# A graph layer on one core: the share of node one-hots that ScalarE makes, and two chunks moved from the scattered to the shared columns

## The chip, the cores and the metric

The kernel runs on one core of a Trainium2 chip. The metric is device time in microseconds (us) of one execution. Where this text says "chunk", it means 2,048 edges.

## What is computed

200,000 edges, sorted by receiver `dst`, carry 64 features each; 6,250 nodes carry 64 features each. The features of the edges are summed by receiver and by sender, put beside the node's own, and go through two dense layers; the result is added to `x` and normalised:

```python
in_agg = jax.ops.segment_sum(edge_feat, receivers, num_segments=N_NODES)
out_agg = jax.ops.segment_sum(edge_feat, senders, num_segments=N_NODES)
to_updater = jnp.concatenate([in_agg, out_agg, node_feat], axis=1)
h = jax.nn.relu(to_updater @ W1 + b1)
x = _layernorm(x + h @ W2 + b2)
```

The receivers are sorted, so that their sums (`in_agg`) need only a window of 64 nodes at a time; the senders (`src`) are not, and their sums (`out_agg`) are made in the two ways below. The work around the change is on this unsorted side.

## The kernel before, in words

The edges are 98 chunks of 128 partitions x 16 columns. Each fp32 feature is split into three bf16 parts (`split_hi`, `split_mid`, `split_lo`), so that products on TensorE stay exact. For the sorted side every chunk makes a one-hot of its window (L1258) and 48 small matmuls (`sum_windows`, L1631).

For the unsorted side a column of 128 edges is treated in one of two ways.

- **Scattered.** TensorE first adds up the rows of a column that have the same node (`payload_quad`, four columns at a time: the nodes are spread over the partitions, L1638; VectorE compares, `same`, L1335; TensorE multiplies, L1717 and L1719; ScalarE evicts the payload, L867 and L868). GpSimd then adds each column into one of four tables in HBM by an indirect DMA (L755), one instruction a column.
- **Shared.** Twelve of a chunk's 16 columns are compacted into two "slot tiles" for every one of 11 node pairs (a pair is 2 x 286 nodes) by one-hot matmuls (`to_slot`, L1269; L1655), evicted by ScalarE (L850) and stored in HBM. Later all slot tiles of a node pair are loaded again (`load_part`, L607 and L610, 8 parts a pair into a ring of 4 buffers), and each tile of 128 slots is summed into its pair's nodes: one one-hot of 128 x 286 says which node a slot belongs to (`to_node`), and six matmuls of 64 rows x 286 columns (`sum_tiles`, L1679) add it up in PSUM.

The program has five stages, each written out by hand in the queue of every engine: a preamble that ranks the nodes of all shared columns (`ranks`, in two batches); 4 early chunks, scattered whole; `SHARE_CHUNKS` sharing chunks in a loop of pairs, each with 4 columns scattered and 12 shared; `SUMS` summing chunks, scattered whole (the last with 12 columns), between whose pieces the slot tiles are summed; and the dense layers at the end.

A summing chunk has four quarters. In each, four columns are prepared for the scatter (spread, compare, multiply, evict) and then some slot tiles are summed: `unit_tiles` gives 12 tiles (`LEAD`) to each of the first three quarters and the rest to the last. `SUM_FROM` deals the tiles out to the chunks: 20 to the first, `TILES` (one node pair) to the last, and the others share what is left evenly. TensorE takes the tiles in order, two at a time; a one-hot has one of `OH_BUFS` = 24 buffers, which is free again when the tile 24 before it has been summed.

Who makes the one-hot of a tile is decided by its number:

```python
def by_scalar(n):
    return n % ROUND >= BY_VECTOR
```

With `BY_SCALAR` = 1, that is the last of every `ROUND` tiles. VectorE makes one with one instruction (L1308), for even tiles from `iota_h`, for odd ones from `iota_rows`, rows of 26 of 28. ScalarE needs two (`to_far`, L908, the distance, and `from_far`, L916, one less the distance, cut off at zero), does them two tiles at a time and works 12 tiles ahead of VectorE's place in the program (`tiles_to_nodes`, L919). In its queue stand, in the same order, the evictions of the payload, the splits of the next chunk and, at the end of a node pair, the eviction of the sums (`flush`, L938).

## Time and profile before

| | us |
|---|---|
| median of 3 runs (lowest to highest) | 1377.75 (1377.25 to 1380.58) |
| the profiled execution's own time | 1377.55 |
| its span, first to last instruction | 1375.7 |
| busy in the span: TensorE, VectorE, GpSimd, ScalarE | 1145.0, 1224.7, 1093.8, 987.9 |

In the profile PE is TensorE's matmuls and PEld its weight loads, DVE is VectorE, ACT ScalarE, POOL GpSimd, and SP the queue that issues the loads and stores. A busy share over the whole span mixes stages with different limits, so the rows further down are taken by stage. Idle time of an engine is put down to what ended it; "issue" is idle time in which the engine waited for nothing that the profile shows.

### The profile page before, as it was taken

What the parts mean: (1) busy time and instruction counts of PE and PEld (TensorE: products, weight loads), DVE (VectorE), ACT (ScalarE), POOL (GpSimd) and SP (SyncE); (2) the same over time, 40 slices, a digit from 0 to 9 for tenths busy, and PEclk for the clock granted to TensorE, in tenths of its full rate; (3) what the DMA queues carried; (4) which work ended last, traced back from release to release, by engine and by line L of the source; (5) the groups of instructions that cost most, each with busy time, mean ns of one, the idle gap of its engine ahead of it and who ended that gap; (6) DMA issues with size and microseconds to landing.
All of it is one profiled execution on the core that took longest, in us unless ns stands there. A gap on an engine that the chain in (4) does not pass through costs nothing.

```text
span 1375.7 us, 63667 instructions
## 1 busy us (share of the span) xinstructions
PE 1145.0 (83%) x23123; PEld 962.7 (70%) x23123; DVE 1224.7 (89%) x3629; ACT 987.9 (72%) x2259; POOL 1093.8 (80%) x663
## 2 busy tenths in 40 slices
PE   2666688888888888888888878888888888898896
PEld 2546477788778877887777766777767677777543
DVE  6656679999999999999999989899999899998586
ACT  6233689999999999999899976666666666666342
POOL 3878888888888888888888888888888888888433
PEclk9985899999999999999999999999999999999898
DMA  9332489999999999999999998889888888888441
GB/s 302 45 43 16 64 173 215 222 212 216 215 220 212 217 216 223 212 214 215 231 241 244 249 220 214 207 202 228 215 223 207 224 205 207 200 206 202 107 128 44
DMA packets 262842, 263.29 MB, mean 191 GB/s; under 512 B 106099, under 2 KB 223956, under 8 KB 262486
## 3 DMA queue, kind: packets, MB, share of 16 engines
q1 hardware_dynamic: 170152, 231.66, 54.9%
q0 software_dynamic: 92384, 28.77, 27.2%
q8 instruction: 114, 1.87, 0.5%
q10 hardware_dynamic: 144, 0.60, 0.2%
q14 instruction: 48, 0.39, 0.1%
HBM read 146.98 MB, written 113.96 MB: 190 GB/s over the span
## 4 chain that ended last, share of the span: by engine, by line
PE 36%; DMA 22%; issue 19%; POOL 12%; DVE 8%; ACT 2%; SPq 1%; DVEq 0%; POOLq 0%; ACTq 0%
PE psum L1679 20%; DMA out_tables<-payload,target 18%; POOL out_tables L755 11%; PE psum L1655 3%; DVE to_node L1308 3%; DMA feat<-in_edge_attr 2%; PE psum L1631 2%; PE psum L1851 1%; PE psum L1638 1%; PE psum L1842 1%; DMA slots_in<-slot_tiles 1%; PE psum L1719 1%; DVE same L1335 1%; PE psum L1701 1%; PE psum L1863 1%
## 5 line engine op out<-in xcount | busy, mean ns | idle before, releaser
L755 POOL DMA_INDIRECT out_tables<-payload,target x628 | 1060.4, 1688 | 212.1 <-issue 164.8
L1655 PE MATMUL psum<-parts,to_slot 128*128 128x194 bf16 x4836 | 466.0, 248 | 20.3 <-ACT slots_out L850 13.3
L1655 PEld LDWEIGHTS psum<-parts,to_slot 128*128 128x128 bf16 x4836 | 403.0, 98 | 51.1 <-ACT slots_out L850 37.8
L850 ACT ACTIVATE slots_out<-psum 128x388 bf16<-128x388 f32 x936 | 386.4, 474 | 50.3 <-PE psum L1655 36.8
L1679 PE MATMUL psum<-to_node,slots_in 64*64 64x286 bf16 x10296 | 350.2, 283 | 58.1 <-issue 52.4
L1679 PEld LDWEIGHTS psum<-to_node,slots_in 64*64 64x64 bf16 x10296 | 299.9, 106 | 97.0 <-issue 73.4
L1269 DVE TENSOR_SCALAR to_slot<-iota_h,slot 128x640 bf16<-128x640 f16 x936 | 329.5, 399 | 13.6 <-PE psum L1655 9.1
L1308 DVE TENSOR_SCALAR to_node<-iota_h,slot_rel 128x286 bf16<-128x286 f16 x858 | 245.5, 308 | 1.3 <-PE psum L1679 1.1
L1308 DVE TENSOR_SCALAR to_node<-iota_rows,slot_rel 128x286 bf16<-128x286 f16 x572 | 192.6, 337 | 0.0
L916 ACT ACTIVATE to_node<-apart 128x286 bf16<-128x286 bf16 x286 | 117.7, 435 | 68.1 <-PE psum L1679 66.8
L867 ACT ACTIVATE payload<-psum 128x256 f32<-128x256 f32 x157 | 59.2, 377 | 122.4 <-PE psum L1719 114.8
L908 ACT ACTIVATE apart<-iota_h,slot_rel 128x286 bf16<-128x286 f16 x286 | 137.3, 525 | 11.6 <-DVE slot_rel L1280 10.3
L1717 PE MATMUL psum<-parts,same 128*128 128x65 bf16 x628 | 81.2, 200 | 66.1 <-DVE same L1335 60.7
L1717 PEld LDWEIGHTS psum<-parts,same 128*128 128x128 bf16 x628 | 61.5, 101 | 90.8 <-issue 80.9
L1234 DVE TENSOR_TENSOR parts<-rest,parts 128x1024 bf16<-128x1024 f32 x98 | 118.7, 1212 | 1.5 <-ACT parts L839 1.5
L1229 DVE TENSOR_TENSOR rest<-feat,parts 128x1024 f32<-128x1024 f32 x98 | 118.6, 1210 | 0.7 <-ACT parts L829 0.7
L1335 DVE TENSOR_TENSOR same<-psum,cols_code 128x512 bf16<-128x512 f32 x157 | 107.9, 687 | 11.7 <-PE psum L1638 4.0
L829 ACT ACTIVATE parts<-feat 128x1024 bf16<-128x1024 f32 x98 | 105.1, 1072 | 12.3 <-issue 6.5
L839 ACT ACTIVATE parts<-rest 128x1024 bf16<-128x1024 f32 x98 | 104.2, 1063 | 6.9 <-DVE rest L1229 6.8
L1631 PE MATMUL psum<-onehot,parts 128*64 128x64 bf16 x4704 | 102.3, 200 | 1.0 <-issue 1.0
L1631 PEld LDWEIGHTS psum<-onehot,parts 128*64 128x64 bf16 x4704 | 89.0, 115 | 19.0 <-issue 16.6
L1719 PE MATMUL psum<-parts,same 128*128 128x64 bf16 x1256 | 86.2, 199 | 2.3 <-issue 2.3
(137 smaller groups left out, 928.4 us busy)
## 6 DMA issues: line engine op xcount, KB each, us to landing
slot_tiles<-slots_out SPq DMA_DIRECT2D x156, 388.0 KB
feat<-in_edge_attr SPq DMA_DIRECT2D x195, 256.0 KB
slots_in<-slot_tiles SPq DMA_DIRECT2D x168, 242.5 KB
slots_in<-slot_tiles SPq DMA_DIRECT2D x168, 230.4 KB
slot_tiles<-slots_out SPq DMA_DIRECT2D x78, 291.0 KB
out_tables<-payload,target POOLq DMA_INDIRECT x628
out_tables<-zeros POOLq DMA_DIRECT2D x4, 1600.0 KB
feat<-out_tables SPq DMA_DIRECT2D x48, 128.0 KB, 2.3
```

Of the source, the lines that this page charges most:

```text
L755: e.indirect_dma_start(out_tab, at, payload[b][:, t, :], None, element_offset=k * TABLE_ROWS * D, compute_op=ALU.add).then_inc(s_tab[k], 16)
L850: e.activation(slots_out[b][:, g:g + n, m, :], ps_share[r % BANKS][:, 0:n * SLOT_W].rearrange("p (g w) -> p g w", w=SLOT_W), ACT.Copy).the ...
L908: e.activation(apart[:, n % APARTS, :], iota_h[:, 0:HOT], ACT.Abs, bias=slot_rel[p % RING][:, k:k + 1], scale=-1.0).then_inc(s_apart, 1)
L1229: e.tensor_tensor(rest[:, :, :], feat[b][:, :, :], parts[b][:, :, 1:1 + D], ALU.subtract).then_inc(s_rest, 1)
L1234: e.tensor_tensor(parts[b][:, :, 1 + 2 * D:1 + 3 * D], rest[:, :, :], parts[b][:, :, 1 + D:1 + 2 * D], ALU.subtract).then_inc(s_lo, 1)
L1269: last = e.tensor_scalar(to_slot[m][:, COLUMN_FROM[k]:COLUMN_FROM[k + 1]], iota_h[:, 0:COLUMN_SLOTS[k]], slot[:, bass.ds(s, 1), MINI * m + ...
L1308: e.tensor_scalar(hot, numbers, slot_rel[p % RING][:, k:k + 1], None, ALU.is_equal).then_inc(s_to_node, 1)
L1335: e.tensor_tensor(same[quad_buf(q, b, mode)][:, 0:n, :], ps_nodes[:, 0:n * P].rearrange("p (j k) -> p j k", k=P), own, ALU.is_equal).then_ ...
L1631: last = e.matmul(ps_win[b][h], parts[b][:, t, 1 + k * D:1 + (k + 1) * D], onehot[b][:, t // 2, :, t % 2], start=(j == 0 and k == 0), stop ...
L1655: last = e.matmul(ps_share[r % BANKS][:, o:o + SLOT_W], to_slot[m][:, COLUMN_FROM[k] + t * P:COLUMN_FROM[k] + (t + 1) * P], parts[b][:, SH ...
L1679: return e.matmul(ps_groups[g % 2][h][cols, 0:HOT], slots_in[p % RING][rows, j - PART_FROM[p], D * k:D * (k + 1)], to_node[rows, node_buf( ...
L1717: e.matmul(ps_pay[:, o:o + D + 1], w, parts[b][:, t, 0:1 + D], start=True, stop=False)
```

## The change

`ROUND` goes from 6 to 4: ScalarE makes the one-hot of tiles 3, 7, 11, ... where it made those of tiles 5, 11, 17, ... `SUMS` goes from 16 to 14, and what is worked out from it follows: 80 sharing chunks for 78, so a node pair has `TILES` = 160 slot tiles for 156, and all 11 have 1,760 for 1,716; the twelve summing chunks between the first and the last get 1,580 / 12, about 131.7 tiles each, where fourteen got 110; the last gets 160 for 156. ScalarE makes 440 one-hots for 286, VectorE 1,320 for 1,430. The scatters are 604 for 628. A rank batch has 80 tiles for 78. Every part of a node pair has 20 tiles, where parts had 19 or 20.

```diff
-SUMS = 16
+SUMS = 14
...
-ROUND = 6
+ROUND = 4
```

The first place is VectorE's queue in the first quarter of a summing chunk, from the window's one-hot (L1258) on; `to_node` from `iota_h` is an even tile, from `iota_rows` an odd one. Before:

```order
L1258 TENSOR_TENSOR onehot<-rel,iota_twice 128x1024
L1308 TENSOR_SCALAR to_node<-iota_h,slot_rel 128x286
L1308 TENSOR_SCALAR to_node<-iota_rows,slot_rel 128x286
L1308 TENSOR_SCALAR to_node<-iota_h,slot_rel 128x286
L1308 TENSOR_SCALAR to_node<-iota_rows,slot_rel 128x286
L1308 TENSOR_SCALAR to_node<-iota_h,slot_rel 128x286 x2
```

And now, from the same instruction to the split that follows the quarter's 12 tiles:

```order
L1258 TENSOR_TENSOR onehot<-rel,iota_twice 128x1024
L1308 TENSOR_SCALAR to_node<-iota_h,slot_rel 128x286 x2
L1308 TENSOR_SCALAR to_node<-iota_rows,slot_rel 128x286
L1308 TENSOR_SCALAR to_node<-iota_h,slot_rel 128x286 x2
L1308 TENSOR_SCALAR to_node<-iota_rows,slot_rel 128x286
L1308 TENSOR_SCALAR to_node<-iota_h,slot_rel 128x286 x2
L1308 TENSOR_SCALAR to_node<-iota_rows,slot_rel 128x286
L1229 TENSOR_TENSOR rest<-feat,parts 128x1024
```

The tiles that leave VectorE are odd ones: of 12 tiles it made 6 even and 4 odd, and now makes 6 even and 3 odd.

The second place is ScalarE's queue in a first quarter, between the eviction of the payload (L867, L868) and the split of the next chunk (L839) or the next payload. Before:

```order
L867 ACTIVATE payload<-psum 128x256
L868 ACTIVATE again_sign<-psum,cst 128x4
L908 ACTIVATE apart<-iota_h,slot_rel 128x286 x2
L916 ACTIVATE to_node<-apart 128x286 x2
L867 ACTIVATE payload<-psum 128x256
```

And now:

```order
L867 ACTIVATE payload<-psum 128x256
L868 ACTIVATE again_sign<-psum,cst 128x4
L908 ACTIVATE apart<-iota_h,slot_rel 128x286 x2
L916 ACTIVATE to_node<-apart 128x286 x2
L908 ACTIVATE apart<-iota_h,slot_rel 128x286
L916 ACTIVATE to_node<-apart 128x286
L839 ACTIVATE parts<-rest 128x16x64
L867 ACTIVATE payload<-psum 128x256
```

Three tiles stand between two payloads where two stood; the third is done by itself.

The third place is TensorE's queue at the last quarter of a middle chunk, from the last product of the payload over the windows (L1631) to the next chunk's spread (L1638). Before:

```order
L1719 MATMUL psum<-parts,same 128x64 x2
L1638 MATMUL psum<-rows_code,ident_bf 128x512
L1701 MATMUL psum<-halves_sum,fold_mat 64x286
L1631 MATMUL psum<-onehot,parts 64x64 x48
L1679 MATMUL psum<-to_node,slots_in 64x286 x444
L1638 MATMUL psum<-rows_code,ident_bf 128x512
```

And now:

```order
L1719 MATMUL psum<-parts,same 128x64 x2
L1638 MATMUL psum<-rows_code,ident_bf 128x512
L1631 MATMUL psum<-onehot,parts 64x64 x48
L1679 MATMUL psum<-to_node,slots_in 64x286 x576
L1638 MATMUL psum<-rows_code,ident_bf 128x512
```

The run of slot tiles in the last quarter grows from 74 tiles to 96 (six matmuls each); the three quarters ahead of it keep 12 each.

## Rows read from the trace of the kernel before

**Rows 1.** Stretches: preamble and early chunks, sharing, summing, end; busy us (instructions).
```profile
core 0: us, PE busy (x) PEld busy (x) DVE busy (x) ACT busy (x) POOL busy (x), PEclk, DMA share, GB/s
0.00:160.00 160.00, 92.19 (x1289) 73.69 (x1290) 102.53 (x250) 67.79 (x110) 116.28 (x69) 0.85 0.44 90
160.00:803.00 643.00, 566.89 (x9611) 505.19 (x9608) 619.54 (x1479) 578.92 (x1328) 546.63 (x317) 0.99 0.97 218
803.00:1290.00 487.00, 417.84 (x11897) 350.64 (x11895) 447.73 (x1678) 312.17 (x767) 406.38 (x253) 1.00 0.86 207
1290.00:1376.00 86.00, 68.06 (x331) 33.14 (x331) 54.86 (x224) 29.01 (x55) 24.46 (x27) 0.86 0.30 91
```

**Rows 2.** Groups by line, POOL, 803 to 1290 us: busy, mean ns | idle, releasers.
```profile
L755 POOL DMA_INDIRECT out_tables<-payload,target x253 | 406.9, 1608 | 80.9 <-issue 72.7 <-DMA out_tables<-payload,target 7.3 <-ACT again_sign L868 0.9
```

**Rows 3.** Groups by line, DVE, 803 to 1290 us.
```profile
L1308 DVE TENSOR_SCALAR to_node<-iota_h,slot_rel 128x286 bf16<-128x286 f16 x858 | 245.5, 308 | 1.3 <-PE psum L1679 1.1 <-issue 0.2
L1308 DVE TENSOR_SCALAR to_node<-iota_rows,slot_rel 128x286 bf16<-128x286 f16 x572 | 192.6, 337 | 0.0
...
L1280 DVE SCALAR_TENSOR_TENSOR slot_rel<-slots_in,cst 128x19 f32<-128x19 bf16 x88 | 20.6, 235 | 29.7 <-DMA slots_in<-slot_tiles 28.3 <-issue 1.3
```

**Rows 4.** Timeline, PE, last quarter of a chunk: start, us, instructions [idle before <-releaser].
```profile
955.45 4.00 PE L1679 MATMUL psum<-to_node,slots_in 64*64 64x286 bf16 x123 [1.11 <-issue]
960.23 3.98 PE L1679 MATMUL psum<-to_node,slots_in 64*64 64x286 bf16 x123 [0.78 <-issue]
965.54 4.00 PE L1679 MATMUL psum<-to_node,slots_in 64*64 64x286 bf16 x123 [1.32 <-issue]
```

**Rows 5.** The page, DMA queues: packets, MB, share.
```profile
q8 instruction: 114, 1.87, 0.5%
```

**Rows 6.** Stretches: the 14 middle chunks, and tiles of the last.
```profile
816.00:1249.00 433.00, 373.46 (x10655) 313.60 (x10648) 402.68 (x1502) 281.33 (x693) 362.48 (x225) 1.00 0.88 212
1256.00:1289.00 33.00, 28.00 (x868) 24.81 (x868) 26.61 (x112) 17.28 (x42) 27.51 (x19) 1.00 0.69 146
```

**Rows 7.** Groups by line, PE, 803 to 1290 us.
```profile
L1679 PE MATMUL psum<-to_node,slots_in 64*64 64x286 bf16 x10296 | 350.2, 283 | 58.1 <-issue 52.4 <-DVE to_node L1308 3.3 <-ACT to_node L916 1.6
...
L1717 PE MATMUL psum<-parts,same 128*128 128x65 bf16 x244 | 29.9, 195 | 1.3 <-ACT again_sign L868 1.3
L1638 PE MATMUL psum<-rows_code,ident_bf 98*128 98x512 bf16 x60 | 23.4, 390 | 5.8 <-DVE same L1335 4.6 <-issue 1.0
```

**Rows 8.** Timeline, ACT, sharing: three payload evictions, one a chunk.
```profile
402.85 0.38 ACT L867 ACTIVATE payload<-psum 128x256 f32<-128x256 f32 x1
...
411.10 0.36 ACT L867 ACTIVATE payload<-psum 128x256 f32<-128x256 f32 x1
...
419.03 0.38 ACT L867 ACTIVATE payload<-psum 128x256 f32<-128x256 f32 x1
```

**Rows 9.** Chain of waits in order of time, first rank batch: start, us, what.
```profile
49.56 5.44 DVE in_group L1197
...
77.50 4.40 PE psum L1610 x22
81.91 4.38 PE psum L1614 x22
```

**Rows 10.** Timeline, PE, first quarters of a chunk.
```profile
1094.30 1.42 PE L1679 MATMUL psum<-to_node,slots_in 64*64 64x286 bf16 x36 [0.32 <-DVE to_node L1308]
1095.89 1.30 PE L1679 MATMUL psum<-to_node,slots_in 64*64 64x286 bf16 x36 [0.17 <-DVE to_node L1308]
1098.20 0.39 PE L1638 MATMUL psum<-rows_code,ident_bf 98*128 98x512 bf16 x1 [1.02 <-DVE same L1335]
```

**Rows 11.** Groups by line, ACT, 803 to 1290 us.
```profile
L908 ACT ACTIVATE apart<-iota_h,slot_rel 128x286 bf16<-128x286 f16 x286 | 137.3, 525 | 11.6 <-DVE slot_rel L1280 10.3 <-issue 1.3
L916 ACT ACTIVATE to_node<-apart 128x286 bf16<-128x286 bf16 x286 | 117.7, 435 | 68.1 <-PE psum L1679 66.8 <-ACT apart L908 0.5
L867 ACT ACTIVATE payload<-psum 128x256 f32<-128x256 f32 x62 | 23.8, 384 | 73.2 <-PE psum L1719 72.2 <-issue 1.0
```

**Rows 12.** Timeline, PE, from summing to the dense layers.
```profile
1288.83 0.69 PE L1679 MATMUL psum<-to_node,slots_in 64*64 64x286 bf16 x13 [0.47 <-issue]
1294.15 1.08 PE L1813 MATMUL psum<-cst,xs 128*128 128x128 f32 x4 [4.63 <-issue]
```

**Rows 13.** Timeline, POOL, the last scatter.
```profile
1288.75 1.55 POOL L755 DMA_INDIRECT out_tables<-payload,target  x1 [0.30 <-issue]
```

## The prediction

> **What bounds the kernel now.** I read the stretches first, since the change moves work between stages [rows 1]. Sharing takes 643 us with VectorE busy for 619.5 of it; summing takes 487 us, and there VectorE (447.7), TensorE (417.8) and GpSimd (406.4) are all close to full. The granted clock is 1.00 in summing, the upper of TensorE's two levels, so the throttle plays no part.
>
> Then I asked which of the three holds the summing stage. GpSimd looks like the answer: it issues a scatter every (406.9 + 80.9) / 253 = 1.93 us, and of its idle time only 8.2 us is a wait for anybody; the rest is its own issue time [rows 2]. So it is full. But full isn't alone: nobody waits for it either. VectorE waits 1.1 us for free one-hot buffers and 28.3 us for slot tiles that have yet to be loaded [rows 3], and those loads go out when TensorE has finished the tiles four parts earlier. An engine that waits there is ahead of TensorE, not behind it.
>
> TensorE's own rows tell the rest. In the last quarter of a chunk it does 123 matmuls in 4.00 us without a break, then stands still for 0.78 to 1.32 us, "issue", and begins again; the count between two stops is the same each time, though a tile has 6 matmuls [rows 4]. With as many weight loads [rows 6] that is some 250 instructions, and the queue of instructions moved 114 packets of 1.87 MB / 114 = 16.4 KB [rows 5]. I read the stops as TensorE running through its code faster than the code comes in. They make 52.4 us before L1679, against 3.3 for VectorE's one-hots and 1.6 for ScalarE's [rows 7].
>
> The last chunk is the cross-check. There GpSimd is busy for 27.5 of 33.0 us and VectorE for 26.6, so neither is full, and the tiles still take 33.00 / 868 = 38.0 ns a matmul; in the middle, with both full, all matmuls took 433.0 / 10,655 = 40.6 ns [rows 6]. So TensorE's own pace, code and all, is 38 ns, and relieving the others can bring at most the difference.
>
> The Trainium skill ("Runtime: NRT & Kernel Launch", section Instruction fetch mechanics) has it that code comes in blocks of 256 instructions, the next fetched while the current one runs, and that crossing a block is "mostly hidden". The rows above disagree with the second half, by 0.78 to 1.32 us a stop. The third rival is what would follow if it held.
>
> **The change, part by part.** The sum is made against the profiled execution's own 1377.55 us (span 1375.7), 0.2 under the median of 1377.75.
>
> *Preamble.* The rank batches work on 80 tiles for 78, 2.6% wider. The widest instructions there are 5.4, 4.4 and 4.4 us [rows 9], so 0.1 us each, twice; between 0 and 2 us in all, taken as +0.5, since most instructions there are short and set by their number.
>
> *Sharing.* Two more chunks. From payload to payload a pair takes 419.03 - 402.85 = 16.2 us [rows 8]. VectorE is busy for 96% of the stage and the DMA engines for 97% [rows 1], so nothing can hide them: **+16.2**. Their six stores, four feature loads and eight scatters are in that pace. The whole stage by its count gives 643 / 78 x 2 = 16.5 as the other end.
>
> *Summing, the count.* A tile costs TensorE 6 x 38.0 = 0.228 us. That leaves 487 - 1,716 x 0.228 = 95.8 us for 16 chunks, 6.0 a chunk: the payload, the windows and what is waited for. Now 44 more tiles, +10.0, and two chunks fewer, -12.0: **-2.0**. The two are of one size because TensorE's work hardly changes: its tiles grow as its scattered chunks shrink.
>
> *Summing, the waits.* Of the 6.0 us of a chunk, (11,897 - 10,296) / 16 = 100 matmuls at 38 ns are 3.8, so 2.2 us are stops [rows 1, 7]. In the first quarters TensorE does wait for VectorE, for one-hots and for `same` [rows 10]; the waits that the rows put down to VectorE are 3.3 + 4.6 = 7.9 us in the stage, 0.5 a chunk [rows 7]. VectorE now makes 9 one-hots a quarter and not 10, and the one that goes is a slow one of 337 ns [rows 3]. Bounds: nothing, if code is what fills the gap, and -31 (14 x 2.2), if every stop goes. I take 0.36 a chunk, most of what is seen: **-5**.
>
> *VectorE, GpSimd, DMA.* VectorE loses 132 odd one-hots and gains 22 even ones, 132 x 192.6 / 572 - 22 x 245.5 / 858 = 38 us; it would be busy for some 410 of 480 us. GpSimd has 220 scatters in the stage at 1.93, 424 us, and begins to wait for targets. Both gains are real and lie beside TensorE: no gain in time. The loads of slot tiles are as many as before, 88 parts, half of them one tile longer; SP's queue loses two chunks' feature loads in summing and gets them back in sharing. The DMA engines are at 0.86 in summing [rows 1] and lose 32 scatters there.
>
> *ScalarE.* A tile costs it (137.3 + 117.7) / 286 = 0.892 us busy, and the rest of its work in the stage is 312.2 - 255.0 = 57 us [rows 1, 11]. Now 440 x 0.892 + 57 x 14/16 = 442 us of some 480, the fullest of the engines but still under the stage. It waits 66.8 us for free buffers and 72.2 for the payload's products today [rows 11], and both shrink. Taken as nothing; if that cover is gone, see the last rival.
>
> *End.* TensorE's last tile is at 1289 us and the dense layers begin 4.6 us of "issue" later [rows 12]; the last scatter is at 1288.8 too [rows 13]. With 220 scatters GpSimd is done first, but TensorE still sets the end: 0.
>
> Sum: 0.5 + 16.2 - 2.0 - 5.0 = +9.7, so **1387 us**, 0.7% slower. Two runs of this kernel can be told apart from about 0.3%, 4.1 us.
>
> **The rivals.**
>
> *Faster: the chunk's stops all belonged to VectorE and GpSimd.* Place: the first three quarters, where payload and tiles alternate. For it: both engines are full in the middle chunks, and their pace of 40.6 ns against 38.0 says that something is lost there. Against it: only 0.5 us a chunk is put down to VectorE. Price: 14 x 2.2 = -31, so 1377.55 + 16.7 - 2 - 31 = 1361. It decides from 1.4 us a chunk on (19 us), where the result is over 0.3% faster.
>
> *No change: the whole of the VectorE time counts.* Three or four quarter-sections a chunk, each one odd one-hot shorter, are 1.0 to 1.35 us; if TensorE waits that much less, 14 to 19 us come back in place of 5, and the time is 1373 to 1378, about 1376.
>
> *Much faster: the stops are no property of the code.* Were they to go, tiles would run at the burst's 4.00 / 123 = 32.5 ns, 0.195 us a tile; TensorE would need 1,760 x 0.195 + 84 = 427 us, and ScalarE's 442 would set the stage: -45 + 16.7, 1349. Against it: the stops come after the same number of instructions wherever I look. This is the time by the skill's "mostly hidden".
>
> *Much slower: ScalarE is late.* A middle chunk has 32.9 of its tiles, 29.3 us, and 3.6 of other work; if the wait for the payload's products (72.2 / 16 = 4.5 us a chunk) can't shrink, that is 37.4 against 131.7 x 0.228 + 5.6 = 35.7 for TensorE, 1.7 x 12 = +20: 1407. Against it: it works 12 tiles ahead, and 24 buffers are 5.5 us of slack.
>
> That the change doesn't do what it says can be left out: the order has it, 444 matmuls turned 576 and two one-hots on ScalarE turned three.
>
> **How the numbers follow.** Forecast 0.52; no change 0.21; faster 0.13; much faster 0.03; ScalarE late 0.11. The likeliest case alone reaches from 1382 (waits -10) to 1393 (no relief, 16.5 for sharing, 2 in the preamble). The range of 1370 to 1398 takes in the case of no change, and leaves out most of the faster ones and a late ScalarE, 2 in 10. Slower by over 0.3%: forecast and ScalarE, 0.63. Within 0.3%: 0.21. Faster: 0.16.
>
> **What would show it.** Sharing longer by 16 us, to about 659; summing about 480 long; the stops after some 123 matmuls still there, 50 us before L1679; waits of GpSimd for targets or payload where it had none, its last scatter well ahead of TensorE's last tile; ScalarE busy for about 440 us. It is wrong if TensorE's pace in a last quarter differs from 38 ns, if a middle chunk takes under 34 or over 37 us, or if TensorE's waits before L1679 are put down to ScalarE.

## The result, and the profile after

The changed kernel takes 1396.87 us (median of 10 runs, 1388.39 to 1404.8), the kernel before on the same chip 1376.84 (10 runs, 1371.0 to 1380.58): a ratio of 1.0154, 95% interval 1.0127 to 1.0182. It is slower, as forecast, and the time lies inside the range; but +1.5% is over twice the +0.7% that the sum gave. The profiled execution took 1398.23 us, its span 1396.4.

The stretches of the changed kernel, cut at the same places of the program as [rows 1] and with the same columns:

```profile
0.00:162.00 162.00, 93.38 (x1289) 74.97 (x1290) 103.86 (x249) 68.60 (x110) 116.70 (x69) 0.84 0.44 89
162.00:829.00 667.00, 582.80 (x9845) 517.91 (x9842) 631.40 (x1515) 593.70 (x1360) 563.90 (x324) 0.99 0.98 215
829.00:1319.00 490.00, 418.58 (x11973) 359.86 (x11972) 411.52 (x1554) 415.30 (x1056) 352.72 (x222) 0.99 0.85 208
1319.00:1397.00 78.00, 62.31 (x333) 30.81 (x331) 53.31 (x222) 29.32 (x56) 24.17 (x26) 0.92 0.29 91
```

With the ends of the stages read to a tenth of a us from the timeline (the first payload eviction of sharing, the first of summing, the end of the last tile, the last instruction), the difference falls like this:

| | before | after | moved by | forecast |
|---|---|---|---|---|
| preamble and early chunks | 160.1 | 162.2 | +2.1 | +0.5 |
| sharing | 641.7 | 666.8 | +25.1 | +16.2 |
| summing | 487.7 | 490.0 | +2.3 | -7.0 |
| end | 86.2 | 77.4 | -8.8 | 0 |
| span | 1375.7 | 1396.4 | +20.7 | +9.7 |

So three terms of the sum are off: sharing costs 8.9 us more, summing gives back nothing, and the end gives back what nobody had asked of it. Groups by line in the summing stage, 829 to 1319 us, against [rows 7], [rows 2], [rows 3] and [rows 11]:

```profile
L1679 PE MATMUL psum<-to_node,slots_in 64*64 64x286 bf16 x10560 | 357.9, 284 | 67.0 <-issue 62.3 <-ACT to_node L916 3.1 <-DVE to_node L1308 0.8
L755 POOL DMA_INDIRECT out_tables<-payload,target x222 | 353.5, 1593 | 128.4 <-issue 59.5 <-DVE target L1316 58.8 <-DMA out_tables<-payload,target 9.2
...
L908 ACT ACTIVATE apart<-iota_h,slot_rel 128x286 bf16<-128x286 f16 x440 | 210.9, 523 | 1.1 <-DVE slot_rel L1280 1.0
L916 ACT ACTIVATE to_node<-apart 128x286 bf16<-128x286 bf16 x440 | 174.2, 432 | 23.4 <-PE psum L1679 19.1 <-issue 2.2
...
L867 ACT ACTIVATE payload<-psum 128x256 f32<-128x256 f32 x55 | 20.8, 377 | 28.8 <-PE psum L1719 28.6
L1280 DVE SCALAR_TENSOR_TENSOR slot_rel<-slots_in,cst 128x20 f32<-128x20 bf16 x88 | 20.6, 236 | 59.0 <-DMA slots_in<-slot_tiles 58.5
```

TensorE's waits for VectorE's one-hots fell from 3.3 to 0.8 us, and its stops on "issue" grew from 52.4 to 62.3. GpSimd and VectorE have become idle ahead of it: GpSimd now waits 58.8 us for targets where all its waits for others came to 8.2 us, VectorE 58.5 us (28.3) for loads. That is the picture the forecast drew of the stage, without the gain. A last quarter, PE's timeline (as [rows 4]):

```profile
961.47 2.63 PE L1679 MATMUL psum<-to_node,slots_in 64*64 64x286 bf16 x78
965.72 3.99 PE L1679 MATMUL psum<-to_node,slots_in 64*64 64x286 bf16 x123 [1.62 <-issue]
971.21 4.01 PE L1679 MATMUL psum<-to_node,slots_in 64*64 64x286 bf16 x123 [1.50 <-issue]
976.90 3.98 PE L1679 MATMUL psum<-to_node,slots_in 64*64 64x286 bf16 x122 [1.67 <-issue]
982.62 3.99 PE L1679 MATMUL psum<-to_node,slots_in 64*64 64x286 bf16 x123 [1.74 <-issue]
987.40 0.43 PE L1679 MATMUL psum<-to_node,slots_in 64*64 64x286 bf16 x7 [0.80 <-issue]
```

The same 123 matmuls in the same 4.0 us between stops. The stops are 0.8 to 1.7 us here: the pace is no constant. This quarter's 576 matmuls take 26.4 us, 45.8 ns each, and its chunk is the longest of the twelve (39.5 us; they take 34.3 to 39.5, on average (1277.5 - 843.3) / 12 = 36.2).

The trace also holds the transfers of the queue "q8 instruction" [rows 5], 16,384 bytes each, and they show what the stops are. In this quarter such packets land at 964.32, 969.81, 975.32 and 981.07 us, and TensorE begins again at 965.72, 971.21, 976.90 and 982.62, each time 1.4 to 1.6 us later. In the quarter of [rows 4] they land at 958.77, 964.05 and 968.83, and the stops end at 960.23, 965.54 and 970.12. Over the whole stage 55 of 55 stops of 0.35 us or more before L1679 that are put down to "issue" end 1.2 to 1.7 us after a packet has landed (49 of 50 in the kernel before), while a packet comes only every 5.0 us on average.

In sharing, the changed waits are those for the slot tiles' way out. Waits between 162 and 829 us (us in total, times, longest):

```profile
PEld psum L1655 <- ACT slots_out L850: 53.6, 88, 4.3
...
PE psum L1655 <- ACT slots_out L850: 31.9, 72, 4.0
DVE to_slot L1269 <- PE psum L1655: 20.9, 43, 2.9
```

Before, the matmuls of L1655 waited for ScalarE's evictions 13.3 us in 23 waits, their weight loads 37.8 us. ScalarE itself is not slower by its busy time (593.7 us for 80 chunks, 578.9 for 78); what it writes is stored to HBM by SP's queue before its buffer is free again. That pointed to the stores.

### The profile page after: what moved, and what is told of

Read it like the earlier page. It is cut to its first block, busy times and chain, and to the rows that moved or that the text cites. A ratio compares the mean times of both kernels' runs of the same rounds, so it can differ in the third digit from the quotient of the medians.

```text
span 1396.4 us, 64994 instructions
## 1 busy us (share of the span) xinstructions
PE 1157.1 (83%) x23433; PEld 983.6 (70%) x23433; DVE 1200.1 (86%) x3537; ACT 1106.9 (79%) x2581; POOL 1057.5 (76%) x639
## 4 chain that ended last, share of the span: by engine, by line
PE 39%; issue 22%; DMA 15%; POOL 12%; DVE 7%; ACT 3%; POOLq 1%; SPq 1%; DVEq 1%; ACTq 0%
PE psum L1679 22%; POOL out_tables L755 11%; DMA out_tables<-payload,target 11%; PE psum L1655 4%; DMA feat<-in_edge_attr 2%; PE psum L1631 2%; PE psum L1851 1%; PE psum L1594 1%; DVE to_node L1308 1%; PE psum L1638 1%; PE psum L1842 1%; PE psum L1604 1%; PE psum L1719 1%; DVE same L1335 1%; DMA slots_in<-slot_tiles 1%
## 5 line engine op out<-in xcount | busy, mean ns | idle before, releaser
L755 POOL DMA_INDIRECT out_tables<-payload,target x604 | 1024.1, 1696 | 268.1 <-issue 164.5
L1655 PE MATMUL psum<-parts,to_slot 128*128 128x194 bf16 x4960 | 480.8, 249 | 33.7 <-ACT slots_out L850 31.9
L1655 PEld LDWEIGHTS psum<-parts,to_slot 128*128 128x128 bf16 x4960 | 413.8, 98 | 67.4 <-ACT slots_out L850 53.6
L850 ACT ACTIVATE slots_out<-psum 128x388 bf16<-128x388 f32 x960 | 396.4, 473 | 56.0 <-PE psum L1655 40.7
L1679 PE MATMUL psum<-to_node,slots_in 64*64 64x286 bf16 x10560 | 357.9, 284 | 67.0 <-issue 62.3
L1679 PEld LDWEIGHTS psum<-to_node,slots_in 64*64 64x64 bf16 x10560 | 314.0, 106 | 102.2 <-issue 85.8
L1269 DVE TENSOR_SCALAR to_slot<-iota_h,slot 128x640 bf16<-128x640 f16 (+1 forms) x960 | 334.6, 395 | 24.1 <-PE psum L1655 20.9
L908 ACT ACTIVATE apart<-iota_h,slot_rel 128x286 bf16<-128x286 f16 x440 | 210.9, 523 | 1.1 <-DVE slot_rel L1280 1.0
L916 ACT ACTIVATE to_node<-apart 128x286 bf16<-128x286 bf16 x440 | 174.2, 432 | 23.4 <-PE psum L1679 19.1
L1308 DVE TENSOR_SCALAR to_node<-iota_rows,slot_rel 128x286 bf16<-128x286 f16 x440 | 149.0, 339 | 0.0
L867 ACT ACTIVATE payload<-psum 128x256 f32<-128x256 f32 x151 | 56.2, 372 | 80.6 <-PE psum L1719 73.0
L839 ACT ACTIVATE parts<-rest 128x1024 bf16<-128x1024 f32 x98 | 104.1, 1062 | 3.2 <-DVE rest L1229 3.2
L1631 PE MATMUL psum<-onehot,parts 128*64 128x64 bf16 x4704 | 100.9, 199 | 0.4 <-issue 0.4
L1631 PEld LDWEIGHTS psum<-onehot,parts 128*64 128x64 bf16 x4704 | 88.4, 114 | 17.8 <-issue 15.7
```

Of the source, the lines that this page charges most:

```text
L755: e.indirect_dma_start(out_tab, at, payload[b][:, t, :], None, element_offset=k * TABLE_ROWS * D, compute_op=ALU.add).then_inc(s_tab[k], 16)
L850: e.activation(slots_out[b][:, g:g + n, m, :], ps_share[r % BANKS][:, 0:n * SLOT_W].rearrange("p (g w) -> p g w", w=SLOT_W), ACT.Copy).the ...
L908: e.activation(apart[:, n % APARTS, :], iota_h[:, 0:HOT], ACT.Abs, bias=slot_rel[p % RING][:, k:k + 1], scale=-1.0).then_inc(s_apart, 1)
L916: e.activation(to_node[:, node_buf(g, i), :], apart[:, n % APARTS, :], ACT.Relu, bias=1.0, scale=-1.0).then_inc(s_to_node_act, 1)
L1269: last = e.tensor_scalar(to_slot[m][:, COLUMN_FROM[k]:COLUMN_FROM[k + 1]], iota_h[:, 0:COLUMN_SLOTS[k]], slot[:, bass.ds(s, 1), MINI * m + ...
L1308: e.tensor_scalar(hot, numbers, slot_rel[p % RING][:, k:k + 1], None, ALU.is_equal).then_inc(s_to_node, 1)
```

## The experiments

Fourteen kernels ran, in four batches, each on a chip of its own; each ratio is to the kernel before, run on the same chip in the same batch. The kernel before took 1376.84 us in the first measurement and 1393.45 (round4_sums16, round6_sums14 and the merged kernels), 1391.58 (after_again, after_pitch, before_pitch, after_halfcols), 1395.16 (grouped, before_pitch32, round6_sums14_pitch) and 1382.89 (before_grouped and the two with few rows) in the batches. So times and stage lengths compare within a batch; from batch to batch only the ratios do. A stage length comes from one execution, and the kernel before was profiled in the first measurement alone. Theory A, the prediction's: TensorE's fetch of its code sets the summing stage, and sharing costs two chunks at the old pace. Its rivals: the division of the one-hots sets the summing stage; and, after the first batch, something about the stores makes every sharing chunk longer.

### Each half of the change alone

**round4_sums16** changes only the share of ScalarE, **round6_sums14** only the chunks.

```diff
-ROUND = 6
+ROUND = 4
```

> Only the share of one-hots is changed: ScalarE makes one in four, with 78 sharing chunks and 16 summing chunks as before. If TensorE's code and the 252 scatters of GpSimd set the summing stage, nothing is gained: 1372 to 1382 us, summing 484 to 490. If ScalarE is late with its one-hots, the stage grows by over 5 us and TensorE's waits before L1679 are put down to ScalarE. If VectorE was the hold, the stage falls by over 5 us.

Measured: ratio 0.9993 (0.9965 to 1.0021); sharing 648.7 us, summing 497.4, end 82.4. The forecast in us was missed (1391.17), because this chip is slower with the kernel before too (1393.45); by the ratio, one-hots moved to ScalarE are worth nothing that can be seen, 4.9 us at the most.

```diff
-SUMS = 16
+SUMS = 14
```

> Only the chunks are moved: 80 sharing, 14 summing, ScalarE makes one one-hot in six. If two more sharing chunks are the whole loss and TensorE's code sets summing, the time is that of the change: 1390 to 1402 us, summing 485 to 493. If ScalarE's one-hots are what made summing no shorter, this one is faster than the change by over 6 us. If VectorE's load mattered, it is slower than the change by over 6 us.

Measured: ratio 1.0375 (1.0325 to 1.0425), 1444.67 us; sharing 707.3, summing 496.8, end 77.4. The first reading's 1390 to 1402 us was missed by far. By its words the third one fits, slower than the change by over 6 us, but the next kernel shows that the share of the one-hots isn't what does it. Two halves with -0.1% and +3.75% don't add to the +1.5% of the first measurement, and 707.3 - 648.7 = 58.6 us in sharing, on one chip, is not two chunks' worth. The long sharing stage comes with `SUMS`, and its length differs between batches. The changed kernel itself was therefore run once more, **after_again**, beside the next kernels:

> The changed kernel itself, beside the others on one chip. If the long sharing stage of the two earlier kernels with 80 sharing chunks comes with their slot table and not with their one-hots, it is as long here: 690 to 710 us from the first sharing payload to the first summing one on the same kind of chip, or some 4% longer a chunk than in the kernel before on any. If ROUND made it, the stage is under 670.

Measured: ratio 1.0452 (1.0386 to 1.0518); sharing 712.0, summing 499.2, end 77.7. The sharing stage is 2 us over the range of the first reading and 42 over the limit of the second: `ROUND` didn't make it. The same kernel cost 1.5% in the first measurement and costs 4.5% in this batch; 45 us of its own difference of 56 lie in sharing. Whether that comes from the chip or from where in memory the table lies was not tried.

### The length of a row of the slot table

A slot tile is stored as 128 rows of 194 bf16 elements, two tiles a chunk, so 776 bytes a row. A partition's row of the table in HBM holds `TILES` of them: 156 x 388 = 60,528 bytes before, 160 x 388 = 62,080 after. The second is a multiple of 128 (485 x 128), the first leaves 112 (and 16 to a multiple of 32). **after_pitch** makes the changed kernel's rows 56 elements longer, 62,192 bytes, which leaves 112 too; **before_pitch** makes the old kernel's rows 8 elements longer, 60,544 = 473 x 128, and changes nothing else; **before_pitch32** takes 24, 60,576, a multiple of 32 and of neither 64 nor 128.

```diff
-slot_tab = nc.dram_tensor("slot_tiles", (NODE_PAIRS, P, TILES * SLOT_W), bf16, kind="Internal").ap()
+slot_tab = nc.dram_tensor("slot_tiles", (NODE_PAIRS, P, TILES * SLOT_W + 56), bf16, kind="Internal").ap()
```

> The change, with 56 unused elements at the end of each row of the slot table, so that a row is 62,192 bytes long (112 over a multiple of 128, as 60,528 was before) and not 62,080 (485 x 128). If the row length makes the stores slow, the sharing stage comes back to 8.1 to 8.3 us a chunk, 655 to 665 us, and the time falls by as much. If the count of chunks or mere chance makes it long, nothing changes (within 4 us of the changed kernel).

Measured: 1.0101 (1.0059 to 1.0143); sharing 664.5, summing 495.5, end 77.6.

> The kernel before, with 8 unused elements a row: 60,544 bytes, 473 x 128. If the row length makes the stores slow, sharing grows by 8 to 40 us and the time with it, with nothing else changed. If not, the ratio is 0.997 to 1.003.

Measured: 1.0306 (1.0266 to 1.0345), 43.8 us over the kernel before and so a little over the forecast's 40; sharing 698.3, summing 497.8, end 82.8.

> The kernel before with rows of the slot table 24 elements longer: 60,576 bytes, which is a multiple of 32 and of neither 64 nor 128. If the slow stores need a row that is a multiple of 128 (or 64) bytes, the sharing stage keeps its 650 us and the ratio is 0.997 to 1.006. If a multiple of 32 is enough, the sharing stage is as long as in before_pitch, 690 to 705 us, the stores of two chunks in four are slow, and the ratio is 1.025 to 1.035.

Measured: 1.0304 (1.0258 to 1.0349); sharing 685.4, summing 495.8, end 82.6. A multiple of 32 is enough. The stage is shorter than forecast, but the profiled execution was the shortest of five (1425.86 us, median 1437.57).

Eight elements of padding that nobody reads cost the old kernel 3%; 56 of them take 47 us out of the changed one's sharing (712.0 to 664.5). Waits of before_pitch in sharing, and its stretch:

```profile
PEld psum L1655 <- ACT slots_out L850: 93.0, 85, 4.1
...
PE psum L1655 <- ACT slots_out L850: 72.9, 76, 3.9
```

```profile
160.80:859.10 698.30, 581.15 (x9596) 516.40 (x9594) 618.76 (x1476) 582.21 (x1327) 572.21 (x317) 0.97 0.99 200
```

And of after_pitch:

```profile
PEld psum L1655 <- ACT slots_out L850: 48.2, 84, 5.5
...
PE psum L1655 <- ACT slots_out L850: 23.6, 39, 5.2
```

```profile
161.80:826.30 664.50, 581.19 (x9842) 517.45 (x9840) 633.56 (x1515) 593.38 (x1361) 559.45 (x324) 0.99 1.00 216
```

For before_pitch, which also has 78 chunks, VectorE and ScalarE are busy as long as in the kernel before [rows 1] (618.8 and 582.2 us for 619.5 and 578.9); what grew is the matmuls' wait for ScalarE's buffers, to 72.9 us from 13.3. In after_pitch it is 23.6. The stores themselves can be seen in the trace's DMA packets: mean time of a 776-byte packet, by the number of the sharing chunk modulo 4, counted from 0. The 1,408 stores of a chunk (128 rows for each of 11 node pairs) stand together in time, with a pause before the next chunk's. A chunk starts 776 bytes after the one before it in every row, which is 8 more modulo 32, so in a table whose rows are multiples of 32 all stores of a chunk start 0, 8, 16 or 24 bytes behind such a multiple, counted from the table's start.

| ns a packet, chunk mod 4 | row, bytes | 0 | 1 | 2 | 3 | sharing, us |
|---|---|---|---|---|---|---|
| before | 60,528 | 40.5 | 41.2 | 40.5 | 41.0 | 641.7 |
| after | 62,080 | 39.8 | 46.8 | 48.5 | 40.4 | 666.8 |
| after_again | 62,080 | 40.1 | 55.5 | 56.9 | 40.3 | 712.0 |
| before_pitch | 60,544 | 40.1 | 54.7 | 58.1 | 40.7 | 698.3 |
| before_pitch32 | 60,576 | 40.0 | 55.0 | 57.8 | 40.5 | 685.4 |
| after_pitch | 62,192 | 42.2 | 42.3 | 41.9 | 42.3 | 664.5 |

Every kernel whose rows are a multiple of 32 has two slow chunks in four, those that start 8 and 16 bytes behind; the others have none. How slow they are differs between the first measurement and the later batches (47 to 49 ns, 55 to 58 ns), and so does the price of the change. A slow chunk is not slow from its first store: in after_again the first 640 take 38 to 41 ns there too, and the last 128 of the 1,408, in order of time, 101 and 107 ns, where those of the fast chunks take 42 and 43. Rows that leave 16, where half of a chunk's starts are 8 or 16 as well, show a little of it: their last 128 take 47 to 49 ns in the kernel before and 56 to 58 in after_pitch. Why these starts are slow, and why only towards the end of a chunk, is open.

### What sets the summing stage

**round6_sums14_pitch** is after_pitch with ScalarE's old share.

```diff
-ROUND = 4
+ROUND = 6
```

> The changed kernel with the longer rows of after_pitch and with ScalarE making the one-hots of every sixth slot tile, as before the change, so that the 14 sums chunks alone are left of the change. If the fetch of TensorE's code sets the summing stage, the share of ScalarE does nothing: 494 to 500 us of summing, the ratio 1.006 to 1.014 as in after_pitch. If VectorE and GpSimd set it, their larger share makes the stage 10 to 25 us longer, and the ratio is 1.017 or more.

Measured: 1.0072 (1.0045 to 1.0099), summing 502.7, end 77.7. The stage is 3 us longer than the range of the first reading, but the profiled execution was the longest of ten (1412.3 us, median 1405.49); the ratio is inside the range and far from 1.017. With 14 chunks scattered as with 16, no effect of the division of the one-hots can be seen.

**after_halfcols** multiplies half of the columns in every slot-tile matmul, so that the array's work for a tile falls by half while the instructions stay. It leaves out the sums of the other half of each pair's nodes.

```diff
-                    return e.matmul(ps_groups[g % 2][h][cols, 0:HOT],
+                    return e.matmul(ps_groups[g % 2][h][cols, 0:HOT // 2],
...
-                                    to_node[rows, node_buf(g, j), :], start=(j == 0 and k < 2), stop=(j >= TILES - 2 and k == 2))
+                                    to_node[rows, node_buf(g, j), 0:HOT // 2], start=(j == 0 and k < 2), stop=(j >= TILES - 2 and k == 2))
```

> The change with the slot-tile matmuls 143 columns wide and not 286: as many instructions, half the array's work; the sums of the other half of each group's nodes are left out. If TensorE's code sets the summing stage, it stays within 8 us of the changed kernel's, with the stops after as many instructions and longer. If the array's work sets it, it falls by over 30 us.

Measured: summing 493.8 us, beside 499.2 in after_again on the same chip (one execution, 1443.22 us). Groups by line, PE, 840 to 1340 us:

```profile
L1679 PE MATMUL psum<-to_node,slots_in 64*64 64x143 bf16 x9986 | 241.7, 254 | 142.1 <-issue 122.2 <-DVE to_node L1308 11.0 <-ACT to_node L916 7.4
```

Work taken from the array came back as stops: 122.2 us on "issue" for 61.5 in after_again. A matmul with its stop still takes (241.7 + 142.1) / 9,986 = 38.4 ns, next to the 38.0 of the prediction's last chunk. Its stops, too, end with the code: 69 of 70 end 1.2 to 1.7 us after an instruction packet has landed, and the packets come every 5.1 us, as in the changed kernel (5.0), though the matmuls between two stops now take as little as 2.4 us. That leaves no room for the weight loads, whose number is unchanged, as what sets the pace: they are done in the shorter time between the stops. What paces TensorE here is how fast its instructions come.

So the opposite was tried: fewer instructions with the same products. **after_merged** and **before_merged** make two of the three 64 x 64 products of a tile's half in one 64 x 128 matmul, 4 matmuls a tile in place of 6 (and as many weight loads).

```diff
-                    for k in range(2):
-                        for h in range(2):
-                            product(j, k, h, slice(D * k, D * (k + 1)))
+                    for h in range(2):
+                        p, rows = part_of(j), halves[h]
+                        e.matmul(ps_groups[g % 2][h][:, 0:HOT],
+                                 slots_in[p % RING][rows, j - PART_FROM[p], 0:2 * D],
+                                 to_node[rows, node_buf(g, j), :], start=(j == 0), stop=False)
```

> The change, with the products of the first two bf16 parts of a tile's half in one matmul of 128 output rows, where two of 64 stood: four matmuls a tile in place of six, the same work of the array. If TensorE's code sets the summing stage, a tile needs 8 instructions of 12, the stage falls to what ScalarE (442 us busy) and GpSimd (424) need, 445 to 465 us, and the time to 1352 to 1375. If the array's work or ScalarE sets it, the stage stays within 8 us of 490 and the time above 1387.

Measured: 1.1167 (1.1126 to 1.1209), summing 596.6.

> The same merge in the kernel before. GpSimd's 252 scatters at 1.93 us need 486 us whatever TensorE does: if it shares the bound with TensorE's code, summing stays at 480 to 488 and the time at 1368 to 1380, with stops of TensorE now waits for others. If GpSimd is not a bound there, the stage falls by over 10 us.

Measured: 1.0647 (1.0604 to 1.0691), summing 590.8. Both missed by far. The groups by line of after_merged, PE, 870 to 1460 us, and four rows of its timeline:

```profile
L1686 PE MATMUL psum<-to_node,slots_in 64*128 64x286 bf16 x3516 | 370.4, 289 | 1.7 <-ACT to_node L916 1.7
L1679 PE MATMUL psum<-to_node,slots_in 64*64 64x286 bf16 x3516 | 279.1, 307 | 0.0
```

```profile
999.72 0.32 PE L1679 MATMUL psum<-to_node,slots_in 64*64 64x286 bf16 x4
999.97 0.42 PE L1686 MATMUL psum<-to_node,slots_in 64*128 64x286 bf16 x4
1000.32 0.32 PE L1679 MATMUL psum<-to_node,slots_in 64*64 64x286 bf16 x4
1000.57 0.42 PE L1686 MATMUL psum<-to_node,slots_in 64*128 64x286 bf16 x4
```

The stops for code are gone, 0.0 and 1.7 us of waits, but two tiles now take 0.60 us (999.97 to 1000.57) where two tiles' 12 matmuls took 12 x 32.5 ns = 0.39 [rows 4]. The matmuls of the two shapes stand one after the other in pieces of 0.35 and 0.25 us. What both expectations left out is a price for changing the shape twice for every two tiles. **grouped** therefore changes shape once for up to 12 tiles, on top of after_pitch, with 36 one-hot buffers for 24:

```diff
-OH_BUFS = 24
+OH_BUFS = 36
+GROUPED = 12
...
+                for j in range(i, i + n):
...
+                    for h in range(2):
+                        product(j, slice(0, 2 * D), h, slice(0, 2 * D), j == 0, False)
+                for j in range(i, i + n):
...
+                        last = product(j, slice(2 * D, 3 * D), h, slice(D * (j % 2), D * (j % 2 + 1)), False, j >= TILES - 2)
```

> The changed kernel with the slot table's rows 56 elements longer (as in after_pitch), and with the first two thirds of a slot tile's sums made by one 64 x 128 matmul for a whole group of up to 12 tiles, then the last third by 64 x 64 matmuls: 8 instructions of TensorE for a slot tile in place of 12, and one change of shape for a group instead of one for a tile. If the fetch of TensorE's code sets the summing stage, a tile falls from 0.228 us towards 0.20 us or to what ScalarE (442 us busy) and GpSimd (424 us) need: summing 440 to 470 us in place of 495, and the time 15 to 45 us under after_pitch, a ratio to the kernel before of 0.975 to 0.995. If something else sets it, or the groups make the engines wait for buffers, the summing stage stays at 490 to 500 us or grows, and the ratio is 1.005 or more.

Measured: 0.9997 (0.9973 to 1.0021); sharing 663.0, summing 491.5, end 79.8. Groups by line, PE, 840 to 1290 us, the last row of the stage's timeline, and two waits between 840 and 1290 us:

```profile
L1673 PE MATMUL psum<-to_node,slots_in 64*128 64x286 bf16 (+1 forms) x6548 | 359.5, 289 | 29.1 <-DVE to_node L1309 27.5 <-issue 0.6
```

```profile
1307.09 8.90 PE L1673 MATMUL psum<-to_node,slots_in 64*128 64x286 bf16 x172 [1.36 <-DVE to_node L1309]
```

```profile
DVE slot_rel L1281 <- DMA slots_in<-slot_tiles: 65.9, 34, 4.5
PEld psum L1673 <- DVE to_node L1309: 63.5, 136, 3.0
```

The same stretch in after_pitch had 60.3 us of "issue" before these matmuls. They went, and a tile is cheaper than in the merged kernels (the last 43 take 8.90 us, 0.207 each, where a tile took 0.30), so the price lies in changing the shape. But TensorE was busy for 415.25 of the 450 us where it had been for 380.41, and waited 27.5 us for one-hots, whose engine waits 65.9 us for loads. The forecast of 440 to 470 us missed, and the ratio lies between its two readings. On the same chip round6_sums14_pitch, which differs from grouped in ScalarE's share too, took 1405.49 us and grouped 1396.33, so something was gained, 0.65%; the fetch was a limit with two others, TensorE's own matmuls and the loads, close behind it.

Whether the loads are late because the scatters take a part of the DMA engines was asked with **grouped_fewrows**, and whether the stops for code depend on that traffic with **pitch_fewrows** (after_pitch with the same edit).

```diff
-at = bass.IndirectOffsetOnAxis(ap=target[b][:, t:t + 1], axis=0)
+few = slice(0, 8 if mode.sums else P)
+at = bass.IndirectOffsetOnAxis(ap=target[b][few, t:t + 1], axis=0)
...
-e.indirect_dma_start(out_tab, at, payload[b][:, t, :], None,
+e.indirect_dma_start(out_tab, at, payload[b][few, t, :], None,
```

> The kernel grouped with the scatters of the 14 sums chunks cut to 8 rows of 128; it leaves out the other 120 rows of their sums. If the loads of slot tiles are late because the scatters' transfers share the DMA engines with them, the waits for slots_in fall from 72 us to under 25 and the summing stage from 491.5 to 440 to 465 us. If the loads are late because their buffers come free late, the waits stay over 50 us and the stage at 480 us or more.

Measured: summing 477.2 us, one execution. Waits between 840 and 1290 us, and the stretch:

```profile
DVE slot_rel L1282 <- DMA slots_in<-slot_tiles: 68.6, 38, 4.8
```

```profile
840.00:1290.00 450.00, 419.03 (x8042) 278.98 (x8040) 377.47 (x1472) 394.85 (x1013) 293.98 (x212) 0.99 0.73 202
```

Neither reading had it right. The DMA share is 0.73 where it was 0.87 in grouped, yet VectorE waits for its loads as long; they are not late for want of DMA time. The stage is 14 us shorter than in grouped, and 3 us under the second reading, but on another chip. That the loads go out late because their buffers come free late fits these rows, but it wasn't tried with more buffers.

> The kernel after_pitch with the same cut of the scatters, so that TensorE keeps its 12 instructions for a slot tile; it too leaves out 120 of 128 rows of the sums chunks' sums. If the fetch of TensorE's code sets the summing stage whatever the loads do, the stops stay at 55 us or more and the stage within 8 us of 495.5 us, while the waits for slots_in fall. If the stops are there because code and data share the DMA engines, they fall under 40 us and the stage under 480 us.

Measured: summing 490.1 us, one execution; PE, 840 to 1290 us:

```profile
L1680 PE MATMUL psum<-to_node,slots_in 64*64 64x286 bf16 x9766 | 329.3, 283 | 62.4 <-issue 57.0 <-DVE to_node L1309 2.9 <-ACT to_node L917 2.1
```

The stops stay (57.0 for 60.3 in after_pitch), the stage is 5 us shorter: the fetch doesn't depend much on that traffic. The waits for slots_in, which were to fall, stayed here too, at 64.9 us. Beside grouped_fewrows, on the same chip, the stage is 12.9 us longer (490.1 for 477.2, one execution each): that is what the grouped products are worth where the scatters are small.

Last, **before_grouped** puts the grouped products into the kernel before.

> The kernel before (78 chunks sharing, 16 scattered whole, ScalarE at every sixth slot tile, its own slot-table rows of 60,528 bytes) with the grouped 64 x 128 products, 8 instructions of TensorE for a slot tile in place of 12. If the stops for code set the summing stage and nothing stands close behind them, the stage falls from 490 to 497 us to 450 to 470 and the ratio is 0.97 to 0.985. If the loads of slot tiles stand close behind, as the kernel grouped showed with 14 chunks scattered, the stage keeps 485 to 495 us, the waits for slots_in take the place of the stops, and the ratio is 0.99 to 1.00.

Measured: 0.9951 (0.9927 to 0.9974), 1376.31 us beside 1382.89; sharing 642.8, summing 487.0, end 84.0. It is faster than the kernel before by 0.5% (36 one-hot buffers for 24 are a part of that edit), inside the second reading's range but not by its mechanism: between 840 and 1290 us VectorE waits 30.6 us for slots_in, as before (27.8). What took the place of the stops (0.3 us of "issue") are 18.3 us of TensorE's waits for VectorE's one-hots, and GpSimd is as full as before: its scatters take 375.1 us and their idle time, nearly all its own, 75.8 of the 450. With 16 chunks scattered it is not the loads that stand behind the code. In which stage it gains can't be read from these stage lengths, since the profile of the kernel before is of another chip.

## Why the prediction was right and wrong

**Where the sum failed.** Two terms missed upward by some 9 us each, sharing (+16.2, measured +25.1) and summing (-7.0, measured +2.3). That the total came out only 11 us too low is luck: the end gave 8.8 us that the sum had put at nothing, without which the kernel would be some 29 us slower.

**Sharing, +16.2: a step that failed, by its size.** The count of two chunks was right. On one chip, with rows that leave 16, 80 chunks took 658.1 us (pitch_fewrows) and 659.7 (grouped_fewrows) and 78 took 642.8 (before_grouped), 15 to 17 us less; the scatters that the first two cut lie in summing. The step read "Their six stores, four feature loads and eight scatters are in that pace". It took the pace of a chunk from [rows 8] as a property of the chunk; it was one of the slot table too. 156 x 388 bytes is no multiple of 32, 160 x 388 is, and with it two chunks in four store more slowly. That this made 47 us in after_again is shown by after_pitch. That it made the +8.9 us of the first measurement is read from the same two slow chunks in four; no padded kernel ran beside that one. The loss is not passed on one to one: 40 slow chunks x 1,408 stores x 7.5 ns, over 16 DMA engines, are 26 us of their time in the first measurement, and 56 in after_again at 16 ns. No rival had this mechanism. With it taken out, the change costs 1.0% (after_pitch) on a chip where it cost 4.5% with it, and the forecast was 0.7%.

**Summing, the count, -2.0: wrong sign.** The 6.0 us that were to go with a chunk held 2.2 us beside its 100 matmuls, and the rows don't bear out that they are the chunk's: the stage's length fits the number of instructions. 264 matmuls for 44 more tiles, less 200 for two chunks, are 64 more; the stretches show 11,973 for 11,897. Matmuls and weight loads together, 487 us / 23,792 = 20.5 ns before and 490 / 23,945 = 20.5 ns after: one pace, and by it 76 x 2 x 20.5 ns = +3.1 where +2.3 was measured.

**Summing, the waits, -5: none came.** This step failed: it let TensorE gain what it no longer waits for VectorE. The waits put down to VectorE did fall, L1679's from 3.3 to 0.8 us and L1638's from 4.6 to 1.4, but the stops before L1679 grew by 10: time that TensorE doesn't wait for VectorE it waits for code. That is the prediction's own bound of nothing, "if code is what fills the gap". round4_sums16, where no other part of the change is in, shows it best: 0.9993.

**TensorE's code sets the stage: right for the changed kernel.** after_halfcols decides it, half the array's work and the same stage, together with the packets of code after which the stops end. The Trainium skill ("Runtime: NRT & Kernel Launch", section Instruction fetch mechanics) has the crossing of a block of 256 instructions "mostly hidden"; here it is not, with 62.3 us of stops in 490, and the third rival, which followed from it, is out. For the kernel before it is shown that the code makes the stops, but not that it alone sets the stage: GpSimd's scatters need 253 x 1.93 = 488 us for the 487 [rows 2], and before_grouped, without the stops, is no more than 0.5% faster with GpSimd as full. The pace of 38 ns was too even, too: from the end of one stop to the end of the next, with 122 or 123 matmuls, it is 4.6 to 5.3 us in [rows 4] and 4.8 to 5.7 in the quarter shown above. So two of the prediction's signs of being wrong came about with the mechanism intact: a chunk of 39.5 us ("over 37"), and a last quarter at 45.8 ns a matmul for 38.

**The rivals.** *Faster* and *no change* needed relief from VectorE; round4_sums16 shows none, and round6_sums14_pitch, without that relief, is no slower beside the kernel before (1.0072) than after_pitch with it (1.0101). *ScalarE late* would have shown as TensorE waiting for ScalarE: 3.1 us, where the price was 20. ScalarE is busy for 415.3 us, less than the 442 forecast, since a tile costs it (210.9 + 174.2) / 440 = 0.875 us and its other work 30 us, not 50. The upper end of the likeliest case was added up wrongly: 1377.55 + 2 + 16.5 - 2.0 is 1394, not 1393; nothing hangs on it.

**End, 0: it was -8.8.** "TensorE still sets the end" overlooked what TensorE does then. PE's timeline at the end of the changed kernel, against [rows 12]:

```profile
1317.72 1.30 PE L1679 MATMUL psum<-to_node,slots_in 64*64 64x286 bf16 x35
1320.24 0.63 PE L1813 MATMUL psum<-cst,xs 128*128 128x128 f32 x4 [1.21 <-issue]
...
1321.90 1.47 PE L1842 MATMUL psum<-parts,w1xx 64*128 64x256 f32 x8
...
1325.35 3.60 PE L1851 MATMUL psum<-aggT,w1io 128*128 128x512 f32 x8
```

The idle time before the dense layers is 1.21 us for 4.63. Behind the long one the granted clock was 0.57 between 1294 and 1309 us, nearer the lower of TensorE's two levels, and the same two groups took 2.52 and 5.37 us; behind the short one it is 1.00 between 1320 and 1329. The idle time gives 3.4 us, the slower groups 5.3 (13.5 us from L1701 to the end of L1851 for 8.2).

The idle time is a stop for code as well. An instruction packet lands at 1292.55 us in the kernel before and the dense layers begin at 1294.15; in the changed kernel the times are 1318.66 and 1320.24. In all 16 traces it is 1.5 to 1.9 us from the one to the other. What differs is when that packet sets out: 1.8 us after the end of the last tile before, 1.3 us ahead of it now. As far as these rows show, the gain comes with where in TensorE's code the change of stage falls, which nobody had worked out and no run varied by itself. It comes with the chunks and not with ScalarE: the end takes 77.4 to 77.7 us in round6_sums14, after_again and after_pitch, 82.4 to 82.8 in round4_sums16 and the two kernels with 78 chunks and padded rows. The scatters being done early (the last ends 9.2 us ahead of the last tile where it ended 0.8 behind it) is not the reason: in after_merged the last one ends 22 us ahead, and the idle time is 4.17 us and the end 85.9.

## What to carry to other kernels

When a size changes, look at what it does to every address: a row length that becomes a multiple of 32 bytes made half of the small stores slower here, and in a stage whose DMA engines are at 0.97 much of the loss arrives. A few elements of padding are worth trying on both sides: 56 of them took 47 us out of one kernel, 8 put 44 into the other. Where an engine is stopped by its own code, count instructions, not busy time: work that another engine takes over, or that is made smaller without making it fewer, buys nothing. And before a limit is taken away, ask how close the next ones stand: here 60 us of stops went and the time fell by 0.65%, with TensorE's own matmuls and the late loads close behind.

## What the runs showed of the hardware

- Stores of 776 bytes into rows whose length is a multiple of 32 bytes: 53 to 59 ns a packet on average for starts 8 and 16 bytes behind such a multiple, 40 to 41 for the others (47 to 49 and 40 in the first measurement). The slow ones stand towards the end of a chunk's 1,408 stores, with 97 to 114 ns for the last 128 (76 to 77 in the first measurement).
- TensorE's instruction stream in runs of small matmuls: one packet of 16,384 bytes every 5.0 to 5.1 us, with the full array's work and with half of it; stops after some 123 matmuls and as many weight loads, which end 1.2 to 1.7 us after a packet has landed. They are hardly shorter when the scatters' traffic is taken away (57.0 us for 60.3).
- 64 x 128 matmuls that alternate with 64 x 64 ones in blocks of four take 0.60 us for two tiles, where 64 x 64 ones alone take 0.39; alternating once for up to 12 tiles, two take 0.41.
- One kernel can cost 1.5% or 4.5% against another in two batches, each with an interval no wider than 1.3%: an interval from one batch doesn't hold for the others.
